# TensorE's order of work while w2 loads: one product, one quarter and six multiplications change places

## What was changed

`second_half(0)` moves ahead of `product(3)`. The quarters 1 and 2 move one place forward as well: quarter 1 now stands ahead of `finish_factors(0)`, and quarter 2 ahead of `turn_across`. Of quarter 3, one piece of the contraction stands ahead of `finish_factors(1)` (before, two), two stand behind it, and the last one stands behind `layer(1, 4)`. No multiplication is added or dropped, and no other engine's program changes.

```diff
@@ -992,26 +992,27 @@
             pe.wait_ge(spread_ready, 1)
-            for n in range(PER_TILE):
+            for n in range(PER_TILE - 1):
                 product(n)
 
             pe.wait_ge(x_lo, 2)
             second_half(0)
+            product(3)
+            second_half(1)
             finish_factors(0)
             product(4)
-            second_half(1)
+            second_half(2)
             turn_across()
             product(5)
-            second_half(2)
             ranks(0)
             product(6)
             ranks(1)
             product(7)
-            second_half(3, range(2))
+            second_half(3, range(1))
 
             pe.wait_ge(ranks_ready, HALVES)
             finish_factors(1)
-            second_half(3, range(2, KC))
+            second_half(3, range(1, 3))
...
             layer(1, 4)
+            second_half(3, range(3, KC))
 
             pe.wait_ge(ranks_ready, HALVES)
             add_lowrank(1)
```

## The computation

```python
ae = layernorm(cond, ln_g, ln_b)                 # 8 x 512
h = gelu(ae @ w1 + b1)                           # 8 x 512
x_a, x_b = split(h @ w2 + b2)                    # each 8 x 512 x 8; w2 is 512 x 8192 (16 MB)
layer = base + einsum('bdr,bkr->bdk', x_a, x_b)  # 8 x 512 x 512
y = x + einsum('btc,bco->bto', x, layer)
out = x + y + (fp8(y) @ fp8(weight).T * scales + bias)   # the product in brackets rounded to bf16
```

## Baseline

| | before |
|---|---|
| median of 3 runs | 300.32 us (300.18 to 301.34) |
| the profiled execution's own time | 300.62 us |
| its span in the profile | 298.6 us |
| TensorE matmul busy | 276.7 us (93%) |
| VectorE busy | 185.2 us (62%) |
| ScalarE busy | 135.3 us (45%) |
| mean granted TensorE clock | 0.992 |
| HBM traffic over the span | 264 GB/s |

### Its profile

How to read it: one execution, slowest core, us unless ns; L and a number is a source line. 1 busy time by engine, 2 the same in 40 slices (tenths; PEclk the granted TensorE clock), 3 DMA queues, 4 the chain that set the end, 5 groups by cost and what they waited for, 6 DMA issues and landing times.

```text
span 298.6 us, 3321 instructions
## 1 busy us (share of the span) xinstructions
PE 276.7 (93%) x1301; PEld 192.0 (64%) x1307; DVE 185.2 (62%) x182; ACT 135.3 (45%) x124; POOL 34.6 (12%) x41
## 2 busy tenths in 40 slices
PE   0599799998999999999999999999999999999990
PEld 0466155657888887888888888888887544444440
DVE  2523012347787599957737837827714996999663
ACT  3435021335344635334434434533511699666661
POOL 1450000000000000000000000000000057991000
PEclk9999999999999999999999999999999999999996
DMA  7999999989990000299940000000693959999997
GB/s 239 372 413 424 421 420 410 399 289 435 424 403 2 0 2 1 68 496 316 369 160 0 0 0 0 0 0 0 233 360 125 387 104 256 275 230 284 387 418 319
DMA packets 12428, 70.49 MB, mean 236 GB/s; under 512 B 1776, under 2 KB 1776, under 8 KB 8064
## 3 DMA queue, kind: packets, MB, share of 16 engines
q1 hardware_dynamic: 10112, 61.93, 53.2%
q0 software_dynamic: 2304, 8.39, 12.1%
HBM read 53.53 MB, written 25.17 MB: 264 GB/s over the span
## 4 chain that ended last, share of the span: by engine, by line
PE 84%; DMA 9%; SPq 2%; DVE 1%; issue 1%; ACT 1%; DVEq 0%
PE ps L1056 51%; PE ps L1104 19%; DMA y<-in_w 9%; PE ps L881 4%; PE ps L944 3%; PE ps L1032 2%; PE ps L983 2%; PE ps L931 1%; SPq L293 1%; PE ps L1091 1%; SPq L277 1%; ACT y L539 0%; DVEq L52 0%; PE ps L952 0%; PE ps L990 0%
## 5 line engine op out<-in xcount | busy, mean ns | idle before, releaser
L1056 PE MATMUL ps<-part_hi,layer_hi 128*128 128x512 f32 x224 | 87.4, 390 | 0.9 <-DVE layer_lo L774 0.9
L1056 PE MATMUL ps<-part_lo,layer_hi 128*128 128x512 f32 x224 | 87.2, 389 | 0.0
L1056 PE MATMUL ps<-part_hi,layer_lo 128*128 128x512 f32 x224 | 87.2, 389 | 0.0
L1104 PE MATMUL ps<-y,w_q 128*128 128x512 bf16 x250 | 57.7, 387 | 0.5
L676 DVE TENSOR_REDUCE tile_max<-y (+1 forms) x31 | 37.2, 1215 | 32.8 <-ACT y L453 32.8
L1056 PEld LDWEIGHTS ps<-part_hi,layer_hi 128*128 128x128 f32 x224 | 42.1, 188 | 10.2 <-issue 1.7
L1056 PEld LDWEIGHTS ps<-part_hi,layer_lo 128*128 128x128 f32 x224 | 42.1, 188 | 8.9
L1056 PEld LDWEIGHTS ps<-part_lo,layer_hi 128*128 128x128 f32 x224 | 42.1, 188 | 8.4
L1104 PEld LDWEIGHTS ps<-y,w_q 128*128 128x128 bf16 x256 | 24.2, 96 | 33.7 <-DVE y L820 0.7
L443 ACT ACTIVATE part_hi<-y 128x2048 fp32r (+1 forms) x15 | 28.7, 1915 | 24.8 <-PE ps L1056 24.8
L453 ACT ACTIVATE y<-ps 128x1024 f32 (+1 forms) x31 | 31.2, 1015 | 17.5 <-PE ps L1056 17.5
(11 more groups left out here) (111 smaller groups left out, 199.2 us busy)
## 6 DMA issues: line engine op xcount, KB each, us to landing
y<-in_w SPq DMA_DIRECT2D x18, 1024.0 KB, 10.6
y<-in_x SPq DMA_DIRECT2D x6, 2048.0 KB, 10.2
out<-y POOLq DMA_DIRECT2D x12, 512.0 KB, 8.2
y<-in_x SPq DMA_DIRECT2D x4, 1024.0 KB, 12.3
resid_a<-in_x SPq DMA_DIRECT2D x4, 1024.0 KB, 6.2
resid_b<-in_x SPq DMA_DIRECT2D x4, 1024.0 KB, 7.9
out<-resid_a SPq DMA_DIRECT2D x8, 512.0 KB, 8.6
out<-resid_b SPq DMA_DIRECT2D x7, 512.0 KB, 6.1
```

What stands on the lines that cost most here:

```text
L1056: last = pe.matmul(ps[:, first_bank + c, :], w_part, x_part[h][:, k, :], start=(k == 0 and w_part is w_hi and x_part is part_hi), stop=(k ...
L1104: return pe.matmul(ps[:, 2 * j + h, :], w_q[:, k, P * j:P * (j + 1)], q(t, k, h), start=start, stop=stop)
```

## Timing with the edit

Faster: a run takes 0.56% less time than it did.

| | before | after |
|---|---|---|
| median | 300.39 us (6 runs, 300.18 to 301.34) | 299.17 us (6 runs, 298.43 to 299.25) |
| ratio after to before | | 0.9944, 95% interval 0.9923 to 0.9965 |
| the profiled execution's own time | 300.62 us | 299.25 us |
| its span | 298.6 us | 297.0 us |

By the medians the change saves 1.22 us, or 0.4%. The ratio on record, 0.9944, is not the quotient of these two medians: it stands for 1.7 us, and its interval for 1.05 to 2.31 us. The saving is clear of noise, its size is not known closer than that. The forecast was 2.5 us; 299.17 us lies inside the forecast range of 297.0 to 299.6 us, at its slow end. Whether the kernel is faster by more or by less than 0.5%, the line that the prediction gave its chances by, stays open, as the interval holds both.

What follows compares the result with a forecast made beforehand. The prediction took TensorE as the engine that everything else follows where the change acts. Its terms summed to 2.2 - 0.2 + 0.7 - 0.2 = 2.5 us, so 300.3 - 2.5 = 297.8 us, range 297.0 to 299.6.

Steps and rivals of the forecast that it cites:

- the line that the prediction gave its chances by: Whole kernel's time: faster by over 0.5% 0.82, within 0.5% 0.15, slower by over 0.5% 0.03.
- the first term: TensorE after product 2: twelve multiplications (2.95 us) fill the 2.18 us wait for w2's eighth slice; about 2.2 us gained.
- estimated to land at 59.0 us: Last w2 slice, ahead of product 7: issued at about 46.1, five transfers take about 12.9 us; product 7 wants 58.8.
- The second hole: TensorE idles 0.93 us before batch 1 until VectorE writes the layer's low part; three moved multiplications, about 0.75 us, fit.
- 0.7 less 0.2 us: Batch 1: start 0.7 us earlier; 0.2 us charged as only three multiplications cover ScalarE's product copy before the spread.
- the 0.2 us charged for w2: At product 7: charge for w2's last slice landing at about 59.0, when product 7 would want to start at 58.8.
- the gain would reach the end: Behind this stage TensorE hardly waits, so the 2.5 us gain should reach the kernel's end, giving 297.8 us.

## Review

### Why the prediction was half right

**The cause of the gain was right.** In the kernel before, TensorE stood idle ahead of product 3 until a slice of w2 had landed, and a quarter of batch 0 that needs nothing of w2 now runs there. Proof: 13 extra multiplications, 2.95 us together, ahead of that place cost the kernel before only 1.12 us, since the idle time takes up the rest, and the changed kernel 2.88 us; and with that delay in both kernels the change no longer makes a measurable difference (302.17 us against 301.82 us). With nothing moved but product 3 and the quarters 0, 1 and 2, the kernel took 299.05 us against 300.66 us, so this part carries the gain.

**The step that failed is the size of the first term, "the hole is filled ... TensorE runs about 2.2 us ahead".** The 2.18 us were read from a single execution. The hole is a difference of two times, and mainly one of them moves: where product 3 waited for w2 it started at 35.67, 35.64 and 35.37 us, while TensorE was ready for it anywhere from 33.45 to 34.85 us in nine traces (less 2.95 us in the two kernels with the delay), much of that by its first twelve multiplications, which took 4.37 to 5.46 us. The profiled kernel before was among the earliest (33.49 us), so its hole was among the largest; in two other traces with the same order up to there it was 1.88 and 0.52 us. That 299.17 us still fell into the forecast range is owed to the width of the range, which ended at 299.6 us.

**What the hole is typically.** In nine traces TensorE was ready at 34.04 us on average, 1.3 to 1.6 us ahead of the three starts of product 3. The times give the same, if nothing is lost at the end. By the traces the whole change is worth the hole plus 0.38 us. Product 3 and the quarters 0, 1 and 2 moved alone are worth the hole less 0.20 us. The delay of 2.95 us costs the kernel before 2.76 us less the hole. The 95% intervals of the timings were 1.05 to 2.31 and 0.87 to 1.86 us saved by the whole change, 0.93 to 2.13 us saved by the part alone, and 0.60 to 1.74 us lost by the delay; only holes of 1.1 to 1.5 us fit all four. A hole of 2.18 us would make the whole change worth 2.56 us, above both of its intervals. A hole of 1.3 us gives a gain of 1.7 us; measured were 1.2 and 1.4 us by the medians, and 1.7 and 1.4 us by the ratios.

**The other terms.** The last slice of w2 was estimated to land at 59.0 us and landed at 58.91 us in the one trace where TensorE waited for it, so w2 keeps up, just. The second hole, ahead of batch 1, shrank from 0.93 to 0.23 us as said. Its gain was put at 0.7 less 0.2 us. In the changed kernel the multiplications ahead of the spread of batch 1 took 0.69 us less (0.89 us, where they took 1.58 us) and the spread itself 0.15 us more (1.87 us after 1.72 us), which is close to both numbers. Not foreseen was that the new order changes once more between the 32-column products and the others, which costs 0.35 us from product 2 to product 7 where there is no hole. Beside a hole it is only 0.16 us (25.47 us against 25.31 us from product 3 to product 7 before), because product 3 had to start afresh there as well. By luck the 0.2 us charged for w2 covered it: counted from the end of product 2, the stage became 2.56 us shorter in the two traces, against 2.5 us forecast.

**That the gain would reach the end** holds for TensorE: the last product ended 2.32 us sooner. In the profiled pair 0.8 us were then lost in the wait for the last store (4.8 us after 4.0 us). This cannot be all of the miss. With the accumulating stores left out of both kernels that wait is 2.4 us in both traces, and the last product still ended only 1.02 us sooner; the medians of that pair are 1.38 us apart. And a second trace of the changed kernel had 3.8 us.

**What stays open.** How the missing time divides between a shorter hole and a longer wait for the last store is not shown. The seven traces with all stores have TensorE ready at 33.82 us on average, which makes a hole of 1.8 us, and a change worth 2.2 us: then up to 1 us would be lost elsewhere. Three of the four traces with three multiplications behind the layer, and all stores in place, had a wait for the last store of 4.8 to 5.0 us, and none of the three without them (3.9 to 4.1 us); and moving those three as well saved no more than moving product 3 and the quarters 0, 1 and 2 alone (299.17 and 299.29 us, against 299.05 us). That may be chance; one trace of the four had 3.8 us, and no run here sets the length of that wait by itself.

### What to carry to other kernels

An idle time that waits for a steady stream of loads is a buffer: a delay of 2.95 us ahead of it cost 1.12 us here. It swallows whatever comes late ahead of it, and its length in one profile is one sample. Before booking it as gain, look at several traces, or put a known delay ahead of it and time what it swallows. Once it is filled, a late start reaches the end. And count how often an order changes between kinds of multiplication: moving work into a hole may split a block that ran faster as one.

### What was not expected of the hardware

- The same twelve 128x512 multiplications at the start took 4.37 to 5.46 us in nine traces, against 2.95 us later on, and the granted clock read 1.00 throughout.
- Two 16-multiplication products of 32 columns took 3.57 us back to back and 3.70 us apart, and twelve 128-wide multiplications took 2.79 us behind their like and 2.98 us behind a product.
- The wait for the last 256 KB store was 3.8 to 5.0 us behind full traffic, differing by 1.0 us between two executions of the same kernel, and 2.4 us in both kernels without the accumulating stores.
